# An attention block with a fixed order of work: the first step's lower maxima placed between its transposed scores

## The diff under test

The 12 FIRST units of the lower half are no longer ahead of the AU: in groups of four they stand behind AU 0, 1 and 3 (LOWER_AT). The SU of the second step that would stand behind AU 0 to 6 are collected and given out together behind AU 6 (SCORES_FROM). The lower half's maximum, its parts, its rows and its weights, which had fixed places in AT, get places in BETWEEN for the first step. Several setup stages get other places; a place n of 40 or more is behind AU n - 40. Long tables are told by their entries that differ.

```diff
@@ schedule tables (entries that differ) @@
-AT = ({... 'load 1': 5, 'load 0': 34}, {...})
+AT = ({... 'load 1': 1, 'load 0': 34}, {...})
@@ rest @@
-                yield what, 0, 0, of
+                yield what, 0, 0, of + [p] * (what != "LOADV")
@@
+def placed(what, of, t):
+    return t == 0 and (what in ("MAX", "PARTS", "WEIGHT") and of == [0] or of == ["rows", 0])
@@ events @@
+    held = []
...
-                if 0 <= its < PAIRS and not without(what, of, 2 * u + par + step):
+                if (u, par) == (0, 0) and what == "SU" and held is not None:
+                    held.append((what, its, (par + step) % 2, of))
+                elif 0 <= its < PAIRS and not without(what, of, 2 * u + par + step) \
+                        and not placed(what, of, 2 * u + par + step):
                     yield what, its, (par + step) % 2, of
-            if u == 0 and par == 0 and what == "AU":
+            if (u, par) == (0, 0) and what == "AU":
+                for group in range(len(LOWER_AT)):
+                    if LOWER_AT[group] == of[0]:
+                        for n in range(FHALF1 + G * group, FHALF1 + G * (group + 1)):
+                            yield "FIRST", 0, 0, [n]
                 yield from rest(NFU + of[0])
+                if of[0] == SCORES_FROM:
+                    yield from held
+                    held = None
@@
-FIRST = [fill xt 0, measure 0, statistics 0, read xt 0, read a 0, norm 0, measure 1, v zero 0, fill a 0, fill b 0, read b 0, statistics 1, norm 1]
+FIRST = [measure 0, statistics 0, read xt 0, norm 0, fill xt 0, read a 0, fill a 0, v zero 0, fill b 0, measure 1, read b 0, statistics 1, norm 1]
+LOWER_AT = (0, 1, 3)
+SCORES_FROM = 6
@@ BETWEEN: stage (piece or half): place before -> after @@
 measure 5: 29 -> 28; statistics 3: 37 -> 30; read rows 1: 35 -> 30; scan 0: 39 -> 37
 third q 0: 4 -> 2; fill v 0: 37 -> 43; read v 0: 40 -> 43; fill v 1: 43 -> 46; read v 1: 43 -> 46
 mask 2: 34 -> 43; mask 3: 38 -> 43; diag 2: 37 -> 45; diag 3: 43 -> 46; weight 1: 45 -> 50
 new: max 0: 49, parts 0: 49, fill rows 0: 52, read rows 0: 52, weight 0: 54
@@
-AHEAD_OF = {"max": ("MAX", 1), "weight": ("WEIGHT", 1), "parts": ("PARTS", 1), "fill rows": ("FILL", "rows", 1),
-            "read rows": ("READ", "rows", 1), "v": ("LOADV",)}
+AHEAD_OF = {"max": ("MAX",), "weight": ("WEIGHT",), "parts": ("PARTS",), "fill rows": ("FILL", "rows"),
+            "read rows": ("READ", "rows"), "v": ("LOADV",)}
@@ events_ahead @@
     for n in range(NFU):
-        yield "FIRST", 0, 0, [n]
+        if n < FHALF1:
+            yield "FIRST", 0, 0, [n]
         yield from rest(n)
```

More of the change, by code:

```diff
@@ L227 @@
 FINISH = {'divide': 28, 'times': 51, 'fill ot': 65, 'read ot': 65, 'fill y': 68, 'read y': 68, 'add': 68, 'store': 62}
-AT = ({'max 0': 3, 'fill out 0': 7, 'read out 0': 7, 'fill rows 0': 10, 'read rows 0': 10, 'v': 14, 'fill rows 1': 32, 'read rows 1': 32, 'fill out 1': 24, 'read out 1': 33, 'weight 0': 13, 'weight 1': 28, 'parts 0': 7, 'parts 1': 25, 'load 1': 5, 'load 0': 34}, {'max 0': 5, 'fill out 0': 5, 'read out 0': 5, 'fill rows 0': 8, 'read rows 0': 10, 'v': 15, 'fill rows 1': 32, 'read rows 1': 32, 'fill out 1': 32, 'read out 1': 30, 'weight 0': 5, 'weight 1': 38, 'parts 0': 3, 'parts 1': 25, 'load 1': 3, 'load 0': 10})
+AT = ({'max 0': 3, 'fill out 0': 7, 'read out 0': 7, 'fill rows 0': 10, 'read rows 0': 10, 'v': 14, 'fill rows 1': 32, 'read rows 1': 32, 'fill out 1': 24, 'read out 1': 33, 'weight 0': 13, 'weight 1': 28, 'parts 0': 7, 'parts 1': 25, 'load 1': 1, 'load 0': 34}, {'max 0': 5, 'fill out 0': 5, 'read out 0': 5, 'fill rows 0': 8, 'read rows 0': 10, 'v': 15, 'fill rows 1': 32, 'read rows 1': 32, 'fill out 1': 32, 'read out 1': 30, 'weight 0': 5, 'weight 1': 38, 'parts 0': 3, 'parts 1': 25, 'load 1': 3, 'load 0': 10})
 def step_order(parity):
@@ L347, in events @@
                     yield "FINISH", PIECES - AHEAD, None, [stage]
-FIRST = [('PREPARE', 'fill xt', 0), ('SETUP', 'measure', 0), ('SETUP', 'statistics', 0), ('PREPARE', 'read xt', 0), ('PREPARE', 'read a', 0), ('PREPARE', 'norm', 0), ('SETUP', 'measure', 1), ('SETUP', 'v zero', 0), ('PREPARE', 'fill a', 0), ('PREPARE', 'fill b', 0), ('PREPARE', 'read b', 0), ('SETUP', 'statistics', 1), ('PREPARE', 'norm', 1)]
-BETWEEN = {('measure', 4): 16, ('mask', 1): 25, ('measure', 5): 29, ('statistics', 2): 30, ('mid q', 1): 7, ('statistics', 3): 37, ('read suf', 1): 55, ('fill v', 1): 43, ('weights', 0): 25, ('mask', 3): 38, ('diag', 0): 27, ('scale', 0): 21, ('load', 0): 14, ('read xt', 1): 2, ('third k', 1): 18, ('read k', 0): 2, ('mid k', 0): 4, ('read v', 1): 43, ('mask', 2): 34, ('spread', 0): 11, ('fill rows', 1): 30, ('parts', 1): 31, ('low k', 0): 7, ('fill a', 1): 4, ('fill v', 0): 37, ('counts', 0): 44, ('max', 1): 28, ('read q', 0): -1, ('others', 1): 50, ('low k', 1): 21, ('others', 0): 31, ('first', 0): -1, ('measure', 3): 6, ('read a', 1): 4, ('read b', 1): 9, ('fill q', 0): -1, ('fill suf', 0): 47, ('scan', 1): 53, ('mid q', 0): -1, ('scan', 0): 39, ('third q', 1): 13, ('read suf', 0): 47, ('fill q', 1): 7, ('first', 1): 10, ('second', 1): 28, ('fill k', 1): 11, ('read v', 0): 40, ('diag', 3): 43, ('fill xt', 1): 3, ('low q', 0): -1, ('diag', 1): 27, ('fill suf', 1): 55, ('scale', 1): 48, ('load', 1): 22, ('measure', 6): 29, ('mid k', 1): 8, ('weight', 1): 45, ('diag', 2): 37, ('low q', 1): 20, ('v', 0): 46, ('read rows', 1): 35, ('read k', 1): 10, ('fill k', 0): 2, ('second', 0): 21, ('mask', 0): 13, ('load', 2): 25, ('load', 3): 36, ('third q', 0): 4, ('measure', 2): 3, ('third k', 0): 10, ('fill b', 1): 4, ('read q', 1): 9}
@@ new lines @@
+FIRST = [('SETUP', 'measure', 0), ('SETUP', 'statistics', 0), ('PREPARE', 'read xt', 0), ('PREPARE', 'norm', 0), ('PREPARE', 'fill xt', 0), ('PREPARE', 'read a', 0), ('PREPARE', 'fill a', 0), ('SETUP', 'v zero', 0), ('PREPARE', 'fill b', 0), ('SETUP', 'measure', 1), ('PREPARE', 'read b', 0), ('SETUP', 'statistics', 1), ('PREPARE', 'norm', 1)]
+LOWER_AT = (0, 1, 3)
+SCORES_FROM = 6
+BETWEEN = {('measure', 4): 16, ('mask', 1): 25, ('measure', 5): 28, ('statistics', 2): 30, ('mid q', 1): 7, ('statistics', 3): 30, ('read suf', 1): 55, ('fill v', 1): 46, ('weights', 0): 25, ('diag', 0): 27, ('scale', 0): 21, ('load', 0): 14, ('read xt', 1): 2, ('third k', 1): 18, ('read k', 0): 2, ('mid k', 0): 4, ('read v', 1): 46, ('mask', 2): 43, ('fill rows', 1): 30, ('parts', 1): 31, ('low k', 0): 7, ('fill a', 1): 4, ('fill v', 0): 43, ('counts', 0): 44, ('spread', 0): 11, ('max', 1): 28, ('scale', 1): 48, ('read q', 0): -1, ('others', 1): 50, ('others', 0): 31, ('first', 0): -1, ('read a', 1): 4, ('read b', 1): 9, ('fill q', 0): -1, ('fill suf', 0): 47, ('scan', 1): 53, ('mid q', 0): -1, ('scan', 0): 37, ('third q', 1): 13, ('read suf', 0): 47, ('fill q', 1): 7, ('first', 1): 10, ('second', 1): 28, ('fill k', 1): 11, ('read v', 0): 43, ('diag', 3): 46, ('measure', 3): 6, ('fill xt', 1): 3, ('low q', 0): -1, ('diag', 1): 27, ('fill suf', 1): 55, ('load', 1): 22, ('measure', 6): 29, ('mid k', 1): 8, ('weight', 1): 50, ('second', 0): 21, ('diag', 2): 45, ('low q', 1): 20, ('low k', 1): 21, ('v', 0): 46, ('read rows', 1): 30, ('read k', 1): 10, ('fill k', 0): 2, ('mask', 0): 13, ('load', 2): 25, ('load', 3): 36, ('third q', 0): 2, ('measure', 2): 3, ('mask', 3): 43, ('third k', 0): 10, ('fill b', 1): 4, ('read q', 1): 9, ('max', 0): 49, ('parts', 0): 49, ('fill rows', 0): 52, ('read rows', 0): 52, ('weight', 0): 54}
```

## The computation

```python
xn = layernorm(x)                                   # x: (4, 1024, 128)
q, k, v = split(xn_heads @ Wqkv + bqkv)             # 16 heads of 8
att = einsum("bhqe,bhke->bhqk", q, k) / sqrt(8)
att = softmax(att * tril(ones, k=-1))
s = einsum("bhqk,bhke->bhqe", att, v) @ Wr + br
g = silu(fp8_roundtrip(xn) @ W_fp8.T + bias)
out = x + s * g
```

## Where the time went without the edit

| | before |
|---|---|
| median of 3 executions | 544.86 us (544.52 to 545.25) |
| the profiled execution's own time | 544.85 us |
| its span in the profile | 543.1 us |
| mean granted TensorE clock | 0.986 |
| TensorE busy | 511.1 us (94%) |
| VectorE busy | 451.3 us (83%) |
| ScalarE busy | 451.3 us (83%) |
| GpSimd busy | 322.6 us (59%) |

### Profiler output for the unedited kernel

The page is one execution under the profiler, slowest core; times in us unless marked ns, Lnnn a source line. Parts: engine busy times, 40 slices in busy tenths (PEclk is TensorE's granted clock), DMA queues, the critical chain, the costliest instruction groups (busy, mean ns, idle before and its releaser), DMA issues.

```text
span 543.1 us, 12908 instructions
## 1 busy us (share of the span) xinstructions
PE 511.1 (94%) x4064; PEld 246.7 (45%) x4118; DVE 451.3 (83%) x851; ACT 451.3 (83%) x942; POOL 322.6 (59%) x689
## 2 busy tenths in 40 slices
PE   8958999999999999999999999999999999999884
PEld 3436445453544445553554445553545444443342
DVE  5998989799897989799897989799897989788424
ACT  2627898899889998899888998899888898898881
POOL 3633775458545885568656785568556555664550
PEclk9977999999999999999999999999999999999999
DMA  8678363013411072023412063023512022000000
GB/s 258 139 194 242 97 217 86 8 47 121 145 47 46 2 232 77 4 64 125 140 46 65 3 222 81 6 65 112 154 47 65 3 74 62 22 2 2 3 21 39
DMA packets 41808, 45.96 MB, mean 85 GB/s; under 512 B 2323, under 2 KB 39559, under 8 KB 41479
## 3 DMA queue, kind: packets, MB, share of 16 engines
q1 hardware_dynamic: 40109, 43.30, 27.2%
q10 hardware_dynamic: 1632, 1.84, 1.1%
HBM read 21.63 MB, written 20.97 MB: 78 GB/s over the span
## 4 chain that ended last, share of the span: by engine, by line
PE 75%; DVE 12%; ACT 5%; issue 4%; ACTq 1%; DMA 1%; POOL 0%; another core or an unknown queue 0%; DVEq 0%; POOLq 0%
PE pv_ps L1037 24%; PE st_ps L1012 20%; PE s_ps L966 20%; DVE tops L1217 5%; PE mix_ps L876 5%; ACT probs L809 3%; PE mix_ps L898 2%; DVE tops L1229 2%; PE mix_ps L937 1%; ACTq L578 1%; ACT diag L776 1%; PE mix_ps L943 1%; DMA x_all<-x 1%; PE mix_ps L918 1%; DVE tops L1247 1%
## 5 line engine op out<-in xcount | busy, mean ns | idle before, releaser
L809 ACT ACTIVATE probs<-st_ps 128x512 f32<-128x512 f32 (+2 forms) x624 | 321.9, 575 | 43.0 <-PE st_ps L1012 37.6
L1217 DVE TENSOR_REDUCE tops<-s_ps 128x1 f32<-128x512 f32 (+4 forms) x465 | 273.7, 631 | 51.0 <-PE s_ps L966 50.0
L966 PE MATMUL s_ps<-k_op,q_op 96*128 96x128 bf16 (+3 forms) x1080 | 197.1, 273 | 9.2 <-DVE tops L1217 4.9
L1012 PE MATMUL st_ps<-q_op,k_op 128*128 128x512 bf16 (+3 forms) x714 | 194.4, 325 | 3.2 <-ACT probs L809 1.4
L1411 POOL TENSOR_SCALAR_AFFINE_SELECT probs<-probs 128x128 f32<-128x128 f32 (+2 forms) x368 | 126.1, 359 | 47.9 <-ACT probs L809 44.4
L1037 PE MATMUL pv_ps<-probs,v_op 128*32 128x512 f32 (+3 forms) x1536 | 153.4, 495 | 0.0
L1012 PEld LDWEIGHTS st_ps<-q_op,k_op 128*128 128x128 bf16 x768 | 68.4, 97 | 121.8 <-ACT probs L809 85.8
L966 PEld LDWEIGHTS s_ps<-k_op,q_op 96*128 96x128 bf16 x1080 | 87.8, 98 | 61.2 <-DVE tops L1217 23.7
L1370 POOL TENSOR_SCALAR_AFFINE_SELECT diag<-diag 128x1024 f32<-128x1024 f32 x64 | 69.8, 1090 | 38.8 <-ACT diag L776 29.7
L776 ACT ACTIVATE diag<-s_ps 128x512 f32<-128x512 f32 x120 | 73.0, 608 | 0.0
L1247 DVE TENSOR_REDUCE tops<-diag 128x8 f32<-128x1024 f32 x60 | 72.5, 1209 | 0.0
(11 more groups left out here) (138 smaller groups left out, 459.7 us busy)
## 6 DMA issues: line engine op xcount, KB each, us to landing
split_dram<-qk_p SPq DMA_DIRECT2D x36, 384.0 KB, 3.4
q_op<-split_dram SPq DMA_DIRECT2D x32, 288.0 KB
k_op<-split_dram SPq DMA_DIRECT2D x32, 288.0 KB
split_dram<-qk_p SPq DMA_DIRECT2D x12, 192.0 KB, 4.6
out<-y SPq DMA_DIRECT2D x8, 256.0 KB, 2.0
x_all<-x SPq DMA_DIRECT2D x3, 512.0 KB, 7.2
split_dram<-qk_p SPq DMA_DIRECT2D x12, 96.0 KB, 2.2
split_dram<-qk_p ACTq DMA_DIRECT2D x12, 96.0 KB, 4.6
```

Of the source, the lines that this page charges most:

```text
L809: act.activation(probs[:, buffer(n, t, RING, NAU), 0:w], st_ps[:, buffer(n, t, STBANKS, NAU), 0:w], ACT.Exp, scale=SCALE)\
L966: mm = pe.matmul(s_ps[:, buffer(n, t, SBANKS, NSU), c * w:(c + 1) * w], q_op[0:MROW, t % OPS, h, P * i:P * (i + 1)], k_op[0:MROW, t % OPS, ...
L1012: mm = pe.matmul(st_ps[:, buffer(n, t, STBANKS, NAU), c * nq:(c + 1) * nq], k_op[:, t % OPS, h, P * kb:P * (kb + 1)], q_op[:, t % OPS, h, ...
L1217: dve.tensor_reduce(tops[:, half, i % 4, heads[0]:heads[-1] + 1, slot], s_ps[:, buffer(n, t, SBANKS, NSU), 0:len(heads) * nk * P].rearrang ...
```

## A guess before measuring

VectorE was taken to bound the kernel where the change acts (30 to 60 us), TensorE after 62 us. The delay on VectorE, carried to the end, gave 544.9 + 0.9 = 545.8 us, range 542.6 to 548.0.

## On the chip

Run time went up by 1.7%.

| | before | after |
|---|---|---|
| median | 544.78 us (4 runs) | 553.57 us (553.51 to 556.13, 4 runs) |
| ratio after to before | | 1.0171, 95% interval 1.0159 to 1.0183 |
| the profiled execution's own time | 544.85 us | 553.51 us |
| its span | 543.1 us | 551.8 us |
| mean granted TensorE clock | 0.986 | 0.977 |

The change costs 8.8 us (553.57 - 544.78). The work is the same. All of the loss is there before 82 us: 7.1 us at the first PV, 8.6 us at the second step's upper maximum, and 8.6 us still at the third's. After that the two kernels run alike.

The account below looks back on a forecast made before the run.

Parts of the forecast that it names:

- The sum's only term, that the second step's reductions come about 1 us later,: On VectorE: the second step's reductions stand about 1 us later than before; the sum adds 0.9 us.
- The 53.67 us of the forecast: Place in the timeline before the change from which the second step's reductions were expected about 1 us later.
- The moved statistics and scan fill VectorE until then: On VectorE: the moved statistics and scan keep it filled until the diagonal units can be filled, copied, masked and reduced.
- Transposed scores and lower products from about 40 us: First step: exponentials can start near 40 us, some 6 us earlier; lower products come after the rows, near 40 us.
- That VectorE bounds this stretch: 30 to 60 us: VectorE is the bound, not yet TensorE, with only 2.6 us unused in the first twenty.
- The late lower units as the cost: First lower reductions, before at 34.35 us, follow products near 40 us; bank reuse ties TensorE to VectorE, where the cost lies.
- About 2 us of idle VectorE behind the diagonal units: Behind the first step's diagonal chain, VectorE should idle about 2 us.
- The hold as what leaves the gap open: Second step's scores, held until after the seventh transposed unit, leave nothing to fill VectorE's gap of about 2 us.
- The clock: Early TensorE: less work there may also hold the clock low longer; no size given.
- ScalarE's head start: Exponentials some 6 us earlier; if carried through with VectorE's gaps mostly filled, about 543 us; faster by over 0.2%: 0.34.
- That the delay is carried to the end: After 62 us TensorE is the limit with unchanged work, so the 0.9 us delay lasts to the end.

## Afterwards

### Why the prediction was wrong: moved setup stages were counted as filler

Direction right, size not: slower by 0.9 us was forecast (545.8 us, at most 548.0), slower by 8.8 us was measured (553.57 against 544.78 us). The main cause that the runs show is the new places of setup stages. With these places alone, the lower units ahead and nothing held, the kernel took 552.2 us: 7.6 us more than before (5.8 us in the fastest of its four executions). With the copies of the upper maxima's rows and the second statistics put back 4.8 us of these went, with the V products put back 3.8 us, with both 6.4 us.

One thing stays open. In the changed kernel itself the delay comes with the lower units: the last of them ends at 52.6 us instead of 44.2 us, and from there to the first PV it takes 10.3 us, before 11.6. With all of them ahead again and the rest of the change kept they ended at 47.3 us, but the way to the first PV grew to 15.0 us and the kernel still took 553.3 us. So beside the new places the late lower units cost nothing more. What they cost, or gain, with the old places was not run, and how the 8.8 us of the changed kernel divide between the two is not shown.

- **The sum's only term, that the second step's reductions come about 1 us later,** was mis-sized: the first of them started at 58.26 us instead of 49.92 us, 8.3 us later. (The 53.67 us of the forecast is not the first of them.) The next two steps are what it was built on.
- **"The moved statistics and scan fill VectorE until then"** is the step that failed. They were counted as filler without a follower. But an engine works through its list in order: at the new place the statistics wait for ScalarE's root and the copies of the rows stand behind them, and with the lower units ahead a reduction that frees a bank stands behind the copies. TensorE waited 2.4 us for it in the kernel with the new places alone. In the changed kernel no lower unit is left for them to delay in this way. The V products, of which before the first was 2.1 us of TensorE work under ScalarE's diagonal copies (44.16 to 46.24 us), came between the transposed scores, one after the other through one shared bank. The prediction did not price them at all.
- **Transposed scores and lower products from about 40 us** was too early. AU 0 waited for an operand load issued at 34.69 us that landed at 42.7 us, with the DMA engines busy 0.97 of the time from 40 to 50 us, and every lower unit stood behind it: the first at 43.32 us. The forecast had the rows' end and not the load's.
- **That VectorE bounds this stretch** was right as a reading and misleading as a sum. It was busy 27.3 of the 30 us before, and 20.5 us in the changed kernel: it did not get more to do, it was made to wait by other engines. How full the bound engine is says how little there is to gain, not how much can be lost.
- **The late lower units as the cost** was not borne out beside the new places: with all of them ahead again and the rest of the change kept the kernel took 553.3 us, against 553.6 us. With only the first group of four ahead it took 550.6 us.
- **About 2 us of idle VectorE behind the diagonal units** was mis-sized: the wait for the masked tiles was 3.77 us in one piece, and 6.8 us more than before were idle from 30 to 60 us.
- **The hold as what leaves the gap open** was right in kind: added alone to the kernel before it cost 2.5 us (547.1 us; two of five executions took only 1.0 us more than before). But shortened to AU 3 in the changed kernel it made things worse (555.9 us), as the second step's scores then stood ahead of the AU and waited for the diagonal buffer.
- **The clock** did stay low longer, to 55 us instead of 47 us. In this stretch it is worth little: with 40 products added whose results nobody reads it was full from 42 to about 55 us, and the stretch from the first lower unit to the first PV shrank from 19.7 to 18.5 us only. What the clock costs over the whole kernel was not measured by itself.
- **ScalarE's head start** as the way to 543 us did not carry: the first exponential started 3.9 us earlier (43.42 against 47.34 us), but by 50 us two had begun, where before four had, and ScalarE was busy 3.76 us from 40 to 50 us, before 6.73 us.
- **That the delay is carried to the end** was right: 8.6 us at 82 us, 8.8 us at the end.

The parts do not add: new places alone 7.6 us, hold alone 2.5 us, together, with the lower units ahead, 8.7 us.

### What to carry to other kernels

When a schedule is moved, price every stage that changes its place, not only those that the change is about: for each, ask what it waits for at its new place, and what stands behind it in its engine's list and frees a buffer for another engine. A consumer placed earlier gains nothing before its last input is there, so read the landing of its loads before counting the gain. And where several places are moved at once, put them back in groups, alone and together: here the part that looked like the change cost nothing on top of the part that looked like tidying. Put each back from both ends, in the old kernel and in the new one; the one kernel not run here, late lower units with the old places, is what keeps the shares open.

### What the runs showed of the hardware

- The granted clock fell to 0.50 (1.2 GHz) in the changed kernel near 32 us, with TensorE idle since about 30 us, and stood there until about 55 us, though TensorE was busy 1.76 to 2.00 of every 2 us from 44 us on, mostly with small float32 products. In the kernel before it was back at 1.00 (2.4 GHz) from 47 us. With those 40 products, 128x512 in bf16, added it was at 1.00 from 42 us to about 55 us, and at 0.50 again from 56 to 58 us, though TensorE had been busy 3.87 of the 4 us before.
- A switch to the table of the exponential takes 1.28 us on ScalarE in every run, and where its input is ready the exponential starts right behind it (49.02 to 50.32 us with the lower units ahead). The Trainium skill, page "ScalarE: Activation LUTs", section "What ACT_TABLE_LOAD costs", gives 1283 ns for the load, with which this agrees, and about 1380 ns of drain on top, which these rows do not show. Where the switch falls is what matters: at 41.69 us in the changed kernel, under the wait for the load, and at 49.02 us with the lower units ahead, where TensorE then stood idle for 2.26 us until an exponential had freed a bank.
